# Two layers in one block: the first layer's low-rank B table is folded first and fetched a chunk at a time, and the second layer's first products move into the first layer's last chunk

## The chip, the cores and the metric

One core of one Trainium2 chip. The metric is the device time of one execution in microseconds (us); of several runs the median is given.

## The reference, cut to what matters

2048 tokens (64 batches of 32) of 512 features pass two layers; each batch picks one low-rank table (a LoRA slot) of 32 in the first layer and one of 16 in the second.

```python
x = x + ffn0(cond0(x, itok_B_0_23))
x = x + ffn1(cond1(x, itok_B_2_6))
# cond0: x @ W.T + b + 2 * (x @ A[slot]) @ B[slot]              rank 16
# ffn0:  take(x * channel_scale, q_perm) @ dequantize(qweight, scales, zeros).T + bias
# cond1: gate, up = x @ W_gate.T, x @ W_up.T     (1376 wide, each + 0.5 * low-rank)
#        (silu(gate) * up) @ W_down.T + 0.5 * low-rank
# ffn1:  rms-norm, three small projections, 50 Sinkhorn rounds on 4 x 4 matrices,
#        a mix of the 4 streams of 128 features and one 128 x 128 product
```

cond0 and ffn0 are both linear, so the kernel multiplies their weights once: G = W folded with the dequantized matrix Q (512 x 512), and the first layer's B table folded with Q (32 slots of 16 rows).

## The kernel before, in words

Every matrix product is made in fp16 with a high and a low part of each operand, three products for one (`PASSES`). ScalarE (ACT) writes the high part, VectorE (DVE) the low part.

**Two blocks.** The program is two `nc.Block()`s, one per layer. In a block each engine runs its own list of instructions in the order written; semaphores order engines among each other. Between the blocks all engines meet (the rows with L244 are the end of the first).

**First layer (L306 to L778).** Setup: Q is dequantized (`dequant`, L549), W and B come in by an indirect DMA, and TensorE (PE) folds: first G (L738, four slices k of 128 rows as they become ready), then a vector of constants (L744), then B (L753, four row blocks m). ACT and DVE take each B block out of PSUM as `bm16` and ACT stores it to the DRAM table `b0_tab` (L509, L513). `bm16` lies in `xs[:, 1]`, the second of two buffers for the split input, so that buffer's first user, `x_high(1)` (L451), waits until the four stores have landed (`wr_b0`).

Then four chunks c of 512 tokens (16 batches, 8 pairs of batches). Per chunk: `x_high`/`x_low` split x; `x_a` multiplies x with the chunk's 16 A slots, gathered into `a0f` (two buffers) by `gather_a` (L294), 16 DMAs of 32 KB; `x_a_parts`, `t_high`, `transposes` and `t_rows` mask, split and transpose the result into `t0_t`; `x_g` (L697) makes four 128 x 512 tiles with G, and `lora` (L715) adds to each the product of `t0_t` with the chunk's eight pair rows of `b0_tab`, which GpSimd (POOL) gathers into `b0g` by eight indirect DMAs (`gather_b`, L408). ACT's `out_up` (L486) takes a tile out of PSUM into one of three `o_sb` buffers (semaphore `o_up`) and POOL's `residual` (L418) adds it to x (semaphore `x1`); a fourth `out_up` waits for the `residual` of the first.

Beside this, 16 pieces k of second-layer weights are loaded by SP into four stages (`load_piece`), split by `piece_high(k)` on ACT and `piece_low(k)` on DVE; pieces 0 to 7 are low-rank tables that SP stores to DRAM (`store_table`), each waiting for the store two before it to free its buffer; pieces 8 to 15 stay on the chip as `wg` and `wu`. In the chunk loops these operations stand between `out_up`s on ACT (L520 to L537), so whatever ACT waits for there holds the chunk's later steps. A chunk's last steps on ACT are `out_up(c, 3)`, `x_high(c + 2)`, and then `t_rows(c + 1)`, which lets `lora(c + 1, 0)` go. SP's queue also holds chunks 2 and 3's `a0f` gathers, in fours behind `store_table` and `load_piece` (L347 to L352).

**Second layer (L780 on).** Eight steps of 256 tokens. Before the first: the splits of x (`split_x`, L978; L1360), `x_a(0, 0)` with the gathered `ag` (L1395), `take_a`, `a_high`, `low_a`, `a_rows` (L1409), and the gathers of `bg`; then `gate_up` (L1424, L1431), `down`, and from step 2 on the Sinkhorn rounds on DVE. The tail is more rounds and the mixing.

Of the kernel before, what the change touches and what calls it, by code (L numbers as in the profile page):

```python
# [32 lines left out]
SP_AG, SP_BG = 2, 2  # L33
# [43 lines left out]
def build(nc, a, out):  # L77
    ctx = ExitStack()
    with ctx:
        def maker(stack):  # L80
# [37 lines left out]
        pick = st("pick", [2 * KT, KT, P], F32)  # L118
        setup.close()
# [24 lines left out]
        bg = l1("bg", [P, G1, GU], F16)  # L144
        ag = l1("ag", [P, B1, 2, GUW], F16)
        xs1 = l1("xs1", [P, 2, 2, KT, C1], F16)
# [4 lines left out]
        yT = l1("yT", [P, T1, KT, P], F32)  # L151
# [3 lines left out]
        ta_f = l1("ta_f", [P, T1 * 2 * 4, RANK], F32)  # L155
        ta_s = l1("ta_s", [P, T1 * 2 * 4, RANK, 4], F16)
        ta_t = l1("ta_t", [P, 2, T1 * 2, P], F16)
# [37 lines left out]
        got_ag, got_ad, got_bg, got_bd, got_first_a, got_first_b = (  # L195
            ctx.enter_context(nc.semaphore(n))
            for n in "got_ag got_ad got_bg got_bd got_first_a got_first_b".split())
# [46 lines left out]
        with ExitStack() as sems0:  # L244
            def sem(name):
                return sems0.enter_context(nc.semaphore(name))
# [16 lines left out]
            got_a_pool = [sem(f"got_a_pool{p}") for p in range(2)]  # L263
            got_a_sp = [sem(f"got_a_sp{p}") for p in range(2)]
# [6 lines left out]

            block = sems0.enter_context(nc.Block())


# [18 lines left out]

            def gather_a(eng, c, batches, got):  # L294

                wait(eng, a_lo, c - 1)
                for b in range(*batches):
                    s = eng.value_load(slot0[0:1, c * B0 + b:c * B0 + b + 1], min_val=0, max_val=SLOTS0 - 1)
                    eng.dma_start(a0f[:, c % 2, b, :],
                                  a["a0"].rearrange("(s p) n -> s p n", p=P)[bass.ds(s, 1)]  # L300
                                  .rearrange("a p n -> (a p) n")).then_inc(got[c % 2], 16)

            def ring(n):
                return p_o[:, n % RING, :]

            @block.sync  # L306
            def _(sp):
# [47 lines left out]
                for dst, src in ((proj[:], a["proj"].rearrange("(t p) n -> p t n", p=P)),  # L355
                                 (base[:], a["base"].broadcast_to([P, NPROJ])),
                                 (gate[:, 0:1], a["gate"].broadcast_to([P, 1])),
# [4 lines left out]
                sp.wait_ge(s_lo, 2 * TABLES)  # L362
                sp.wait_ge(a_lo, N0)
                sp.wait_ge(z_ready, 4)
                sp.wait_ge(ld_small, 4 * 16)
                gather(sp, 0, (table_ag,), (0, SP_AG))
                gather(sp, 0, (table_bg,), (0, SP_BG))
                for s, n in ((ld_q, KT), (ld_const, 4), (ld_small, 4)):
                    sp.wait_ge(s, n * 16)

            @block.gpsimd
            def _(pool):
                pool.iota(shift4[:], [[0, 1]], base=0, channel_multiplier=4).then_inc(consts, 1)
                pool.memset(pick[:], 1.0).then_inc(pick_ready, 1)
                pool.wait_ge(pick_ready, 1)
                pool.affine_select(out=pick[:], in_=pick[:], compare_op=ALU.is_ge, fill=0.0, base=0,
                                   pattern=[[P, KT], [1, P]], channel_multiplier=-64).then_inc(pick_ready, 1)
                pool.wait_ge(pick_ready, 2)
                pool.affine_select(out=pick[:], in_=pick[:], compare_op=ALU.is_ge, fill=0.0, base=63,
                                   pattern=[[-P, KT], [-1, P]], channel_multiplier=64).then_inc(pick_ready, 1)  # L380
                pool.wait_ge(ld_perm, 16)
                for t in range(KT):
                    pool.indirect_dma_start(
                        out=wb_in[:, t, :], out_offset=None, in_=a["wb"],
                        in_offset=bass.IndirectOffsetOnAxis(ap=perm_i[:, t:t + 1], axis=0)).then_inc(ld_wb[t], 16)
# [17 lines left out]
                pool.memset(xT[:, :, TOK:TOK + C1], 0.0).then_inc(consts, 1)  # L403
                pool.wait_ge(ld_slot, 16)
                gather_a(pool, 0, (0, B0), got_a_pool)
                gather_a(pool, 1, (0, B0), got_a_pool)

                def gather_b(c, pairs):  # L408

                    wait(pool, o_ps, (c - 1) * KT)  # L410
                    for g in range(*pairs):
# [31 lines left out]
            def _(act):  # L443
# [7 lines left out]
                def x_high(c):  # L451
                    act.wait_ge(ld_x[c], 16)
                    wait(act, base_done, c - 1)
                    if c == 1:
                        act.wait_ge(wr_b0, KT * 16)
# [1182 lines left out]
```

## Time and profile before

| | us |
|---|---|
| median of 3 runs | 722.38 (721.61 to 727.52) |
| the profiled execution, its own time | 725.42 |
| its span, first to last instruction | 723.8 |
| first gate-up product of the second layer | 167.12 |

The span is what the rows below measure; 725.42 less 723.8 lies around it. A window row gives busy time of each engine in a stretch, then the mean TensorE clock granted there as a share of 2.4 GHz, the mean busy share of the 16 DMA engines, and GB/s. A timeline row is one group of like instructions, with the idle time before it and what ended that in brackets.

### The profile page before, as it was taken

Reading aid. Unit: us, or ns where it says so; the run is one execution under the profiler, and the core shown is the slowest. Engines: PE = TensorE matmul, PEld = TensorE weight load, DVE = VectorE, ACT = ScalarE, POOL = GpSimd, SP = SyncE. Lnnn points to the kernel's source line nnn. Section 1 sums busy time; section 2 is a strip of 40 time slices with the busy share of each in tenths; the row PEclk is TensorE's granted clock in tenths of the full one; section 3 lists DMA queues with packets and bytes.
Section 4 is the critical chain, followed back from the end, with each engine's and each line's share of the span. In section 5 each row is a group of like instructions: output and inputs, shape, how many; then the busy total and the mean of one; then the engine's idle time right before and its main releaser. Section 6 shows DMA issues by size and latency. Waiting matters only on the chain. (4 is left out here: it accounts for less than half of the span.)

```text
span 723.8 us, 17172 instructions
## 1 busy us (share of the span) xinstructions
PE 615.2 (85%) x5346; PEld 432.4 (60%) x5346; DVE 469.6 (65%) x2325; ACT 291.9 (40%) x675; POOL 182.4 (25%) x219
## 2 busy tenths in 40 slices
PE   6993485718999999999998999998999998799408
PEld 2452143316968968968966977975986984443103
DVE  4843646203322432885884885896698699699996
ACT  2524545204325314414423324422432433699307
POOL 6436858710310410410410410310320320000000
PEclk9997697957999999999999999999999999699858
DMA  8698775562452263253253245245226263311102
GB/s 279 246 302 280 233 254 171 123 171 48 139 138 73 61 158 96 61 153 101 62 145 110 56 113 141 54 116 144 55 68 172 52 201 119 122 59 46 44 0 87
DMA packets 76260, 91.43 MB, mean 126 GB/s; under 512 B 46796, under 2 KB 54092, under 8 KB 76180
## 3 DMA queue, kind: packets, MB, share of 16 engines
q1 hardware_dynamic: 69332, 76.13, 37.0%
q0 software_dynamic: 3584, 9.02, 4.0%
q10 hardware_dynamic: 3264, 5.24, 2.4%
q8 instruction: 46, 0.75, 0.4%
q14 instruction: 34, 0.28, 0.1%
HBM read 72.47 MB, written 17.89 MB: 125 GB/s over the span
## 5 line engine op out<-in xcount | busy, mean ns | idle before, releaser
L944 POOL TENSOR_TENSOR acts<-prod,acts 128x256 f16<-128x256 f32 (+1 forms) x88 | 60.7, 693 | 355.9 <-ACT acts L998 355.8
L1484 PE MATMUL p_y<-wd,acts 128*128 128x512 f16 (+1 forms) x528 | 119.1, 379 | 0.0
L1226 DVE TENSOR_TENSOR hr<-hr,inv 128x48 f32<-128x48 f32 (+1 forms) x588 | 108.9, 225 | 0.0
L1424 PE MATMUL p_gu<-xs,wg 128*128 128x256 f16 (+1 forms) x768 | 96.8, 277 | 5.3 <-issue 5.3
L1225 DVE RECIPROCAL inv<-sums 128x12 f32<-128x12 f32 (+1 forms) x588 | 98.2, 209 | 0.0
L1223 DVE TENSOR_REDUCE sums<-hr 128x12 f32<-128x48 f32 (+1 forms) x588 | 97.3, 206 | 0.6
L1424 PE MATMUL p_gu<-xs,wu 128*128 128x256 f16 (+1 forms) x768 | 95.7, 275 | 0.0
L1317 DVE SCALAR_TENSOR_TENSOR prod<-p_gu,sil 128x256 f32<-128x256 f32 x64 | 27.2, 425 | 95.9 <-ACT sil L1043 92.3
L1424 PEld LDWEIGHTS p_gu<-xs,wg 128*128 128x128 f16 (+1 forms) x768 | 75.0, 102 | 15.4 <-issue 6.9
L1484 PEld LDWEIGHTS p_y<-wd,acts 128*128 128x128 f16 (+1 forms) x528 | 50.3, 98 | 55.2
L1567 PE MATMUL p_y<-term,ident 128*128 128x512 f32 x104 | 56.3, 661 | 31.5 <-ACT term L1112 31.0
L1424 PEld LDWEIGHTS p_gu<-xs,wu 128*128 128x128 f16 (+1 forms) x768 | 72.7, 102 | 7.0
L1112 ACT ACTIVATE term<-xT,hg 128x128 f32<-128x128 f32 x192 | 57.3, 405 | 27.5 <-DVE hg L1281 27.5
L1567 PEld LDWEIGHTS p_y<-term,ident 128*128 128x128 f32 x104 | 19.5, 206 | 67.3 <-ACT term L1112 56.8
L1043 ACT ACTIVATE sil<-p_gu 128x256 f32<-128x256 f32 x64 | 24.6, 385 | 82.4 <-PE p_gu L1431 82.2
L998 ACT CAST acts<-prod 128x256 f16<-128x256 f32 (+1 forms) x88 | 35.1, 399 | 31.8 <-DVE prod L1317 31.7
L709 PE MATMUL p_o<-xs,g 128*128 128x512 f16 x192 | 46.9, 399 | 0.0
L412 POOL DMA_INDIRECT b0g<-b_tab,pair_row x32 | 41.5, 1298 | 12.8 <-issue 7.0
L1431 PE MATMUL p_gu<-ta_t,bg 128*128 128x64 f16 (+1 forms) x512 | 36.8, 195 | 0.0
L1431 PEld LDWEIGHTS p_gu<-ta_t,bg 128*128 128x128 f16 (+1 forms) x512 | 33.8, 102 | 2.7
L1424 PE MATMUL p_y<-xs,wu 128*128 128x256 f16 x288 | 35.4, 273 | 0.0
L1424 PE MATMUL p_y<-xs,wg 128*128 128x256 f16 x288 | 35.3, 272 | 0.0
(172 smaller groups left out, 876.4 us busy)
## 6 DMA issues: line engine op xcount, KB each, us to landing
bg<-b_tab SPq DMA_DIRECT2D x60, 344.0 KB, 4.8
ad<-a_tab SPq DMA_DIRECT2D x64, 88.0 KB, 2.4
ag<-a_tab SPq DMA_DIRECT2D x68, 64.0 KB, 2.3
xT<-in_xT SPq DMA_DIRECT2D x4, 1024.0 KB, 10.7
bd<-b_tab SPq DMA_DIRECT2D x64, 64.0 KB, 2.3
base_tok<-base_sb SPq DMA_DIRECT2D x14, 256.0 KB, 4.6
stage<-in_b1t SPq DMA_DIRECT2D x4, 816.0 KB, 9.3
b_tab<-tab_out SPq DMA_DIRECT2D x8, 408.0 KB, 4.1
```

Of the source, the lines that this page charges most:

```text
L412: pool.indirect_dma_start(out=b0g[:, c % 2, g, :], out_offset=None, in_=b0_tab.rearrange("s r h n -> (s r h) n"), in_offset=bass.IndirectO ...
L709: mm = nc.tensor.matmul(ring(2 * KT + c * KT + o), g16[:, sw, i, o * P:(o + 1) * P], xs[:, c % 2, sx, i, :], start=(n == 0 and i == 0), st ...
L944: pool.tensor_tensor(acts[0:m, 1, f, :], prod[0:m, (par * FT + f) % 2, :], acts[0:m, 0, f, :], ALU.subtract).then_inc(act_lo, 1)
L998: nc.scalar.copy(acts[0:m, 0, f, :], prod[0:m, (par * FT + f) % 2, :]).then_inc(act_hi, 1)
L1112: last = nc.scalar.activation(term[:, slot, i * P:(i + 1) * P], tail_y(t)[:, k * P:(k + 1) * P], ACT.Identity, scale=hg[:, t, 4 * i + k:4 ...
L1223: yield nc.vector.tensor_reduce(sums[:, tiles], h if rows else h.rearrange("p t i j -> p t j i"), AX.X, ALU.add)
L1225: yield nc.vector.reciprocal(inv[:, tiles], sums[:, tiles])
L1226: yield nc.vector.tensor_tensor(h, h, inv[:, tiles].unsqueeze(3 if rows else 2).broadcast_to(shape), ALU.mult)
L1424: nc.tensor.matmul(slot[0:m, tab, :], w[:, sw, i, f * P:f * P + m], xs1[:, par, sx, i, :], start=(k == 0 and i == 0), stop=(k == 2 and i = ...
L1431: mm = nc.tensor.matmul(slot[0:m, tab, at:at + PAIR], bg[:, 2 * t + g, col:col + m], ta_t[:, par, 2 * t + tab, (1 - g) * PAIR:(2 - g) * PAIR],
L1484: nc.tensor.matmul(p_y[:, t, :], acts[0:m, sx, i, t * P:(t + 1) * P], wd[0:m, sw, i, :], start=(i == 0 and k == 0), stop=False)
L1567: mm = nc.tensor.matmul(p_y[:, t % 2, :], ident32[:], term[:, (t * 4 + k) % TERMS, :], start=False, stop=(k == 3))
```

## The change

1. **One block.** Both layers' instructions of an engine now follow each other in one list; nothing makes all engines meet between them. Two waits stand in its place: SP waits for all 16 residuals before the second step's gathers, PE for 14 of 16 `out_up`s before the first gate-up.
2. **B first.** PE folds B during setup, slice by slice, and G after it; all four scale products come before the fold. `x_high(1)` and `x_low(1)` move ahead of G's last tile on ACT and DVE.
3. **B rows a chunk at a time.** POOL issues all eight gathers of a chunk together: chunks 0 and 1 at once, chunk c + 2 after the four residuals of chunk c.
4. **A rows.** A third buffer `a0x`; SP gathers chunk 1 and half of chunk 2 before its first table store, POOL the other half; chunk 3 goes in twos instead of chunks 2 and 3 in fours.
5. **Second layer's start.** SP gathers all eight `ag`, POOL four of eight `bg` after chunk 2's residuals. The first splits, `x_a(0, 0)`, `take_a`, `a_high`, `a_rows` are put inside chunk 3; the gate's exponential and ACT's table load stand before `t_rows(3)`. Buffers of the second layer are laid out anew.

```diff
+            def a0_rows(c):
+                return (a0f[:, 0], a0f[:, 1], a0x[:])[c % 3]
 # sync
+                gather_a(sp, 1, (0, B0), got_a_sp)
+                gather_a(sp, 2, (B0 // 2, B0), got_a_sp)
                 for k in range(TABLES):
...
-                    gather_a(sp, 2 + k // 4, (k % 4 * B0 // 4, (k % 4 + 1) * B0 // 4), got_a_sp)
+                    gather_a(sp, 3, (2 * k, 2 * k + 2), got_a_sp)
...
-                gather(sp, 0, (table_ag,), (0, SP_AG))
+                gather(sp, 0, (table_ag,))
+                sp.wait_ge(s_lo, 2 * TABLES)
                 gather(sp, 0, (table_bg,), (0, SP_BG))
...
+                sp.wait_ge(x1, N0 * KT)
 # gpsimd
-                gather_a(pool, 1, (0, B0), got_a_pool)
+                gather_a(pool, 2, (0, B0 // 2), got_a_pool)
...
+                gather_b(0)
+                gather_b(1)
+                for c in range(N0):
+                    for o in range(KT):
+                        residual(c, o)
+                    if c + 2 < N0:
+                        gather_b(c + 2)
+                    if c == N0 - 2:
...
+                        gather(pool, 0, (table_bg[:3] + (got_first_b,),), (SP_BG, G1))
 # scalar
                 for c in range(N0):
                     t_rows(c)
+                    if c == N0 - 1:
...
+                        split_x(0, 0)
...
+                    if c == N0 - 2:
+                        act.wait_ge(ld_const, 4 * 16)
+                        nc.scalar.activation(gsig[:, 0:1], gate[:, 0:1], ACT.Exp, scale=-1.0).then_inc(gate_e, 1)
+                        act.preload_act_table_set("silu_and_others")
 # tensor
+                    if c + 1 < N0:
+                        x_a0(c + 1)
+                    else:
+                        pe.wait_ge(t_f, N0)
+                        x_a(0, 0)
+                    x_g(c, 2)
+                    lora(c, 2)
+                    x_g(c, 3)
+                    if c == N0 - 1:
+                        a_rows(0)
+                    lora(c, 3)
+
+                pe.wait_ge(o_up, N0 * KT - 2)
```

PE from the last chunk's second `x_g` on, before (p_a and p_at are the second layer's first products, p_gu its first gate-up):

```order
L709 MATMUL p_o<-xs,g 128x512 x12
L723 MATMUL p_o<-t_t,b0g 128x64 x16
L709 MATMUL p_o<-xs,g 128x512 x12
L723 MATMUL p_o<-t_t,b0g 128x64 x8
L709 MATMUL p_o<-xs,g 128x512 x12
L723 MATMUL p_o<-t_t,b0g 128x64 x8
L244 UNCONDITIONAL_BRANCH
L1385 UNCONDITIONAL_BRANCH
L1395 MATMUL p_a<-ag,xs 128x128 x24
L1409 MATMUL p_at<-ident,ta_s 128x128 x8
L1424 MATMUL p_gu<-xs,wg 128x256 x12
```

The same place on PE in the changed kernel:

```order
L1485 MATMUL p_o<-xs,g 128x512 x12
L1499 MATMUL p_o<-t_t,b0g 128x64 x16
L1279 MATMUL p_a<-ag,xs 128x128 x24
L1485 MATMUL p_o<-xs,g 128x512 x12
L1499 MATMUL p_o<-t_t,b0g 128x64 x8
L1485 MATMUL p_o<-xs,g 128x512 x12
L1293 MATMUL p_at<-ident,ta_s 128x128 x8
L1499 MATMUL p_o<-t_t,b0g 128x64 x8
L1308 MATMUL p_gu<-xs,wg 128x256 x12
```

The two products of the second layer now stand among chunk 3's, and the branches between the blocks are gone.

POOL from its first b0g gather on (the TENSOR_TENSORs are residuals), before:

```order
L412 DMA b0g<-b_tab,pair_row 128x512 x10
L422 TENSOR_TENSOR xT<-xT,o_sb 128x512
L412 DMA b0g<-b_tab,pair_row 128x512 x2
L422 TENSOR_TENSOR xT<-xT,o_sb 128x512
L412 DMA b0g<-b_tab,pair_row 128x512 x2
L422 TENSOR_TENSOR xT<-xT,o_sb 128x512
```

The same place on POOL in the changed kernel, down to the first bg gather:

```order
L553 DMA b0g<-b_tab,pair_row 128x512 x16
L563 TENSOR_TENSOR xT<-xT,o_sb 128x512 x4
L553 DMA b0g<-b_tab,pair_row 128x512 x8
L563 TENSOR_TENSOR xT<-xT,o_sb 128x512 x4
L553 DMA b0g<-b_tab,pair_row 128x512 x8
L563 TENSOR_TENSOR xT<-xT,o_sb 128x512 x4
L201 UNCONDITIONAL_BRANCH
```

Gathers that alternated with residuals in twos now stand in eights ahead of or behind four residuals.

## Rows read from the trace of the kernel before

**Rows 1.** Windows: the first layer, the passage to the second, its steps.

```profile
5.00:142.00 137.00, 98.28 (x680) 50.02 (x681) 73.27 (x73) 58.91 (x68) 87.71 (x98) 0.86 0.72 240
142.00:167.00 25.00, 4.20 (x41) 3.53 (x39) 3.50 (x8) 3.71 (x6) 5.76 (x7) 0.55 0.62 153
167.00:620.00 453.00, 443.44 (x4478) 352.04 (x4479) 297.05 (x1576) 159.42 (x375) 85.41 (x104) 0.99 0.42 109
```

**Rows 2.** Timeline of PE from 32 to 173 us: start, duration, group.

```profile
32.47 0.99 PE L744 MATMUL p_t<-wb,wq 128*128 128x2 f16 x32
...
45.08 5.34 PE L709 MATMUL p_o<-xs,g 128*128 128x512 f16 x24
...
62.64 2.74 PE L665 MATMUL p_t<-a0g,xs 128*128 128x64 f16 x48 [6.59 <-DVE xs L584]
70.38 1.86 PE L723 MATMUL p_o<-t_t,b0g 128*128 128x64 f16 x32 [5.00 <-DMA b0g<-b_tab,pair_row]
...
90.69 1.01 PE L723 MATMUL p_o<-t_t,b0g 128*128 128x64 f16 x16 [10.74 <-DMA b0g<-b_tab,pair_row]
...
117.56 1.01 PE L723 MATMUL p_o<-t_t,b0g 128*128 128x64 f16 x16 [12.37 <-DMA b0g<-b_tab,pair_row]
...
134.73 1.01 PE L723 MATMUL p_o<-t_t,b0g 128*128 128x64 f16 x16 [2.46 <-DMA b0g<-b_tab,pair_row]
...
159.44 2.72 PE L1395 MATMUL p_a<-ag,xs 128*128 128x128 f16 x24 [17.00 <-DVE xs L1360]
...
167.12 2.72 PE L1424 MATMUL p_gu<-xs,wg 128*128 128x256 f16 x12 [0.72 <-issue]
...
172.27 1.47 PE L1424 MATMUL p_gu<-xs,wg 128*128 128x256 f16 x12
```

**Rows 3.** Timeline of ACT from 83 to 168 us.

```profile
83.51 1.56 ACT L445 ACTIVATE tab_out<-stage 128x1632 f16<-128x1632 f32 x1 [6.03 <-DMA b_tab<-tab_out]
...
87.34 0.57 ACT L472 COPY t_t<-p_tt 128x512 f16<-128x512 f16 x1
...
103.23 1.06 ACT L445 ACTIVATE a0g<-a0f 128x1024 f16<-128x1024 f32 x1 [7.48 <-DMA a0f<-in_a]
...
110.86 0.58 ACT L472 COPY t_t<-p_tt 128x512 f16<-128x512 f16 x1
...
167.04 1.28 ACT L1043 ACT_TABLE_LOAD   x1
```

**Rows 4.** Groups by line up to 167 us: busy, mean ns, idle before.

```profile
L412 POOL DMA_INDIRECT b0g<-b_tab,pair_row x32 | 41.5, 1298 | 12.8 <-issue 7.0 <-DMA b_tab<-xs 5.1
L422 POOL TENSOR_TENSOR xT<-xT,o_sb 128x512 f32<-128x512 f32 x16 | 24.1, 1517 | 10.4 <-ACT o_sb L489 10.2
L584 DVE TENSOR_TENSOR xs<-xT,xs 128x2048 f16<-128x2048 f32 x4 | 9.6, 2406 | 0.9 <-ACT xs L445 0.9
L445 ACT ACTIVATE xs<-xT 128x2048 f16<-128x2048 f32 x4 | 7.6, 1901 | 0.0
```

**Rows 5.** The gathers and residuals one by one: duration min/median/max, first and last start.

```profile
L412 POOL DMA_INDIRECT b0g<-b_tab,pair_row x32: 942/990/2837, 55.1 to 131.7; - x32
L422 POOL TENSOR_TENSOR xT<-xT,o_sb x16: 1252/1278/2488, 71.8 to 146.2; 128x512 f32<-128x512 f32 x16
```

**Rows 6.** DMA issues with median us to landing.

```profile
b_tab<-xs ACTq DMA_DIRECT2D x4, 256.0 KB, 7.3
```

**Rows 7.** Timeline of POOL: the first and the last of its four bg issues.

```profile
137.88 0.55 POOL L206 DMA_DIRECT2D bg<-b_tab  x1 [0.80 <-issue]
...
142.02 0.52 POOL L206 DMA_DIRECT2D bg<-b_tab  x1 [0.79 <-issue]
```

**Rows 8.** The tile bg from 130 to 170 us: its eight first gathers.

```profile
DMA to landing us min/median/max: 3.8/7.6/10.5
```

**Rows 9.** Window from the first table store to piece 7 on ACT.

```profile
34.00:83.50 49.50, 34.36 (x262) 18.29 (x260) 23.93 (x26) 19.21 (x23) 28.80 (x30) 0.86 0.80 264
```

**Rows 10.** Waits of the queue of SP up to 160 us: total, times, longest.

```profile
SPq L321 <- DVE tab_out L542: 19.9, 1, 19.9
```

More of the change, by code:

```diff
@@ L1087, in step, with hi, x_high @@
                                              accum_out=ssq[:, par, t:t + 1]).then_inc(y_up, 1)
+                def hi(out, in_, done, scale=SCALE):
+                    nc.scalar.activation(out, in_, ACT.Identity, scale=scale).then_inc(done, 1)
+                for t in range(KT):
+                    words = a["qT"][t * 16:(t + 1) * 16, :]
+                    act.dma_start(q[:, t, :], words.unsqueeze(1).broadcast_to([16, 8, D])).then_inc(ld_q, 16)
+                def x_high(c):
+                    act.wait_ge(ld_x[c], 16)
+                    wait(act, base_done, c - 1)
+                    if c == 1:
+                        act.wait_ge(wr_b0, KT * 16)
+                    hi(xs[:, c % 2, 0], xT[:, :, c * C0:(c + 1) * C0], x_hi, scale=1.0)
@@ new lines, in _, with store_b0 @@
+                x_high(0)
+                piece_high(0)
+                def store_b0(m):
+                    act.wait_ge(bm_lo, m + 1)
+                    act.dma_start(b0_tab[8 * m:8 * m + 8].rearrange("s r h n -> (s r) h n"),
+                                  bm16[:, :, m, :]).then_inc(wr_b0, 16)
+                act.wait_ge(bm_ps, 1)
+                for m in range(KT):
+                    hi(bm16[:, 0, m, :], ring(m), bm_hi, scale=INV)
+                    if m:
+                        store_b0(m - 1)
@@ new lines, in _ @@
+                a0_high(0)
+                store_b0(KT - 1)
+                piece_high(1)
+                for i in range(KT):
+                    if i == KT - 1:
+                        x_high(1)
+                    act.wait_ge(g_ps, i + 1)
+                    hi(g16[:, 0, i, :], ring(KT + i), g_hi, scale=INV)
+                t_high(0)
+                piece_high(2)
+                a0_high(1)
+                piece_high(3)
+                act.wait_ge(c_done, 2)
+                k = 4
@@ L1089, in _ @@
                 load_wd(0)
                 load_wd(1)
[L1091 to L1094 removed]
                 step(0, 0, first=True)
+                act.wait_ge(x1, 2 * KT)
                 step(1, 1)
+                act.wait_ge(x1, N0 * KT)
                 with act.Fori(1, N1 // 2) as s:
@@ new lines, in lora @@
+                def lora(c, o):
+                    if o == 0:
+                        pe.wait_ge(tt_sb, c + 1)
+                        pe.wait_ge(got_b[c % 2], (c // 2 + 1) * G0 * 16)
+                    for g in range(G0):
+                        cols = slice(g * PAIR, (g + 1) * PAIR)
+                        rows = slice((g ^ 1) * PAIR, ((g ^ 1) + 1) * PAIR)
+                        mm = nc.tensor.matmul(ring(2 * KT + c * KT + o)[:, cols], b0g[:, c % 2, g, o * P:(o + 1) * P],
+                                              t0_t[:, rows], start=False, stop=True, skip_group_check=True)
+                    mm.then_inc(o_ps, 1)
@@ new lines, in _ @@
+                pe.wait_ge(pick_ready, 3)
+                pe.wait_ge(ld_sz, 16)
+                for t in range(KT):
+                    scales_zeros(t)
+                for k in range(KT):
+                    pe.wait_ge(wq_lo, k + 1)
+                    pe.wait_ge(wb_lo, k + 1)
+                    for m in range(KT):
+                        for weights, moving, n in folded(k, D + m * P):
+                            mm = nc.tensor.matmul(ring(m), weights, moving, start=(k == 0 and n == 0),
+                                                  stop=(k == KT - 1 and n == 2))
@@ new lines, in _ @@
+                mm.then_inc(bm_ps, 1)
+                for o in range(KT):
+                    for part in range(2):
+                        for k in range(KT):
+                            mm = nc.tensor.matmul(p_t[:, o, 0:2], wq16[:, part, k, o * P:(o + 1) * P],
+                                                  wb16[:, :, k, 2 * D], start=(part == 0 and k == 0),
+                                                  stop=(part == 1 and k == KT - 1))
+                mm.then_inc(c_ps, 1)
+                for i in range(KT):
+                    if i >= 2:
+                        pe.wait_ge(bm_lo, i - 1)
+                    for k in range(KT):
+                        for weights, moving, n in folded(k, i * P):
+                            mm = nc.tensor.matmul(ring(KT + i), weights, moving, start=(k == 0 and n == 0),
+                                                  stop=(k == KT - 1 and n == 2))
+                    mm.then_inc(g_ps, 1)
@@ new lines, in _ @@
+                x_a0(0)
+                x_g(0, 0)
+                x_g(0, 1)
+                pe.wait_ge(consts, 6)
+                transposes(0)
+                x_g(0, 2)
+                x_g(0, 3)
+                x_a0(1)
+                for o in range(KT):
+                    lora(0, o)
+                for c in range(1, N0):
+                    x_g(c, 0)
+                    transposes(c)
+                    x_g(c, 1)
+                    lora(c, 0)
+                    lora(c, 1)
+                    if c + 1 < N0:
+                        x_a0(c + 1)
+                    else:
+                        pe.wait_ge(t_f, N0)
[3 more added lines that the diff above has]
+                    x_g(c, 3)
+                    if c == N0 - 1:
+                        a_rows(0)
+                    lora(c, 3)
```

820 lines of the change are left out of this document (349 added, 471 removed).

## The prediction, made before the changed kernel ran

> **What bounds the kernel now.** I read the windows first [rows 1]. From 167 to 620 us PE is busy 443.4 of 453 us at a granted clock of 0.99: the second layer is bound by PE, and the tail behind it by DVE's rounds, which the change leaves alone. From 5 to 142 us PE is busy 98.3 of 137 us, the 16 DMA engines 72%, and from 142 to 167 us PE has work for 4.2 of 25 us. So the question is one date: when does the first gate-up product start, now at 167.12 [rows 2]? What follows it moves with it.
>
> The timeline of PE shows where the first layer waits [rows 2]: 6.59 us for `x_low(1)`, and 5.00, 10.74, 12.37 and 2.46 us before the four chunks' first `lora`, each put down to the `b0g` gather; then 17.00 us between the blocks. The gather is only the last to come. ACT's timeline [rows 3] shows what is late just behind it: `t_rows(1)` runs at 87.34, after piece 7 had waited until 83.51 for a table store to land, and `lora(1, 0)` starts at 90.69; piece 9 stands behind `a_high(3)`, which waits until 103.23 for `a0f`, and `t_rows(2)` comes at 110.86. A gather that comes early therefore brings chunk 1 forward by some 3 us and chunk 2 by some 6, and not by the whole waits.
>
> **The change, step by step** (times are dates in the span).
>
> *Fold and first chunk.* B's fold takes G's place and should end about where G's ended, 32.5 [rows 2]. Four blocks go through ACT and DVE and are stored; I put the last store at 36.5 (estimate). Landing took 7.3 us [rows 6], so `wr_b0` at 44. Here the change adds a wait: `x_high(1)`, 1.9 us, and `x_low(1)`, 2.4 us [rows 4], now stand ahead of G's last tile, and behind them are that tile's low part and all of `x_g`. 44 + 1.9 + 2.4 + about 0.5 is 48.8 instead of 45.08: +3.7 (0 if the stores land at once). From there PE has 11.0 us (45.08 to 56.05, where the 6.59 us wait began) and `x_a(1)`, which took 2.74 after the wait [rows 2] and, as an estimate, 1.5 without one: `lora(0)` can start at 61.3. SP's 24 early gathers fall into the 19.9 us in which SP waited [rows 10] and cost nothing; without that cover they would hold back its first table store. POOL issues a gather every (41.5 + 7.0) / 32 = 1.52 us [rows 4]: eight from 44 on end at 56.2, and the nearest landings, 3.8 and 7.3 us [rows 6, 8], give 60 to 63.5. I take `lora(0)` at 61 instead of 70.38.
>
> *Chunk 1.* `lora(0)` to piece 7 on ACT took 13.1 us (70.38 to 83.51), a loop of split, store and landing. Piece 7 thus comes at 74.1 if that holds, at 83.5 if the queue of SP sets it. The DMA engines were 80% busy over 49.5 us from 34 on [rows 9], 39.6 us of work, so they alone could finish at 73.6. I take 77, nearer the loop, as the queue will be fuller. `t_rows(1)` ended 4.4 us after piece 7 began [rows 3]: `lora(1)` at 81.5. Chunk 1's gathers end at 44 + 16 x 1.52 = 68.3 and are there. What is late next is ACT.
>
> *Chunk 2.* `a_high(3)` came 19.7 us after piece 7, behind six loads and stores in the queue of SP; those are the same bytes, so 96.7. `t_rows(2)` ended 8.2 us after it [rows 3]: `lora(2)` at 105 instead of 117.56. `gather_b(2)` starts behind `residual(0, 3)`, about 81, and lands by 100.
>
> *Chunk 3.* Now POOL is late. `out_up(1, 3)` ends two operations before `t_rows(2)`, near 103; `residual(1, 3)` 1.52 us later [rows 4]; eight gathers 12.2 us: 116.7; `residual(2, 0)`: 118.2. Only then may `out_up(2, 3)` run, 0.7 us (estimate, near the 0.57 of `t_rows`), then the table load, 1.28 us [rows 3], and `t_rows(3)`, 0.6 us: 121. The load costs that 1.28 us here and saves it at 167.04. The gathers land between 120.5 and 124. I take `lora(3)` at 122 instead of 134.73.
>
> *The passage.* PE needs 7.7 us from there to the last `lora` (134.73 to 142.44), plus the moved `x_a(0, 0)`, at most 2.7 us [rows 2], and 1 us of transposes: 132.7 and a copy. On POOL three residuals end at 122.7, then four `bg` issues, which took 4.7 us (137.88 to 142.54 [rows 7]): 127.4; landing took 3.8 to 10.5, median 7.6 us [rows 8]: 135.0. So the last `bg` decides, and the first gate-up starts at 135. PE will have been idle about two us by then; I give no credit for a warmer start, of which the bounds are 0 and 2.5 us (twelve products took 2.72 us at 167.12 and 1.47 at 172.27 [rows 2], 1.25 us more, and gate and up are two such groups).
>
> *Behind it.* SP's second-step gathers now wait for the last residual instead of the meeting of the engines. They then start about as the gate-ups do, and the step before their first use holds 22 groups of gate and up products, far longer than a landing: cover enough. The weights of `down`, whose load ACT issues after the last `out_up`, have by an estimate some 10 us less ahead of the first gate-up, and the same products as cover. I put both at 0.
>
> **The sum.** 167.1 - 135 = 32 us. Of it 12.7 us come from the chunks (134.73 to 122) and 19.4 us from the passage (32.4 us from `lora(3)` to the first gate-up, now 13). From the profiled execution's 725.42 us that leaves 693.4; this execution is 3.0 us above the median of the runs, 722.38, and against that I forecast **690**. For the forecast's own range: piece 7 at 74.1 with the fast landing (3.8) and a warm start, 3 + 3.8 + 2.5 us less, gives 681; piece 7 at 83.5 and the slow landing, 6.5 + 2.9 us more, gives 700.
>
> **The rivals.**
>
> *The DMA engines hold the first layer where it is.* The chunks bring no byte less. If the queue of SP sets the dates, piece 7 stays at 83.5, `lora(3)` at 134.7, and only the passage gains: 134.7 + 7.7 + 2.7 + 1 = 146, and with all `bg` late 147. That is 20 us: 702. For it: the busy share of 0.80 in the stretch that must shrink [rows 9]. Against it: the rest of that stretch, 9.9 us, was idle, and ACT, DVE and PE waited for each other in it. The Trainium skill ("DMA: Bandwidth & Descriptors", Issuing engines are not separate DMA queues) says that DMAs from different engines share the same 16 DMA engines, so spreading issues saves only issue time; by that rule moving gathers from POOL to SP gives nothing, and the time would be this rival's. The share of 0.80 agrees with it in part.
>
> *POOL alone is the bound.* If no landing and no ACT wait holds POOL, its list runs through: 44 + 32 x 1.52 + 12 x 1.52 + 4.7 + 7.6 = 123.1, and with a warm start 46 us are saved: 676. For it: the long waits on `a0f` and the table store may shrink when the queue is less bunched. Against it: POOL's residuals need `out_up`s that stand behind pieces 7 and 9.
>
> *POOL's gathers are slowed by DVE, and the kernel gets slower.* Gathers lasted 0.94 to 2.84 us, residuals 1.25 to 2.49 [rows 5]. All 32 gathers and 12 residuals now stand in POOL's one line before `bg`, packed into the stretch in which DVE splits pieces. At the longest of each, with the 0.22 us of issue gap: 44 + 32 x 3.06 + 12 x 2.49 + 12.3 = 184, 17 us later than 167: 739. It decides from a mean of 2.5 us a gather, against 1.52 now. For it: the long ones lie beside DVE's work on SBUF operands. Against it: the median is 0.99. The Trainium skill ("SBUF — State Buffer", SBUF: two separate sides) says that DVE and GpSimd take a shared pair of ports as an exclusive lock, and that a DMA issued on GpSimd then cannot write its descriptors. The 0.94 and 2.84 us agree with it; were every gather caught, the time would be this rival's 739 instead of 690.
>
> **How the numbers follow.** The forecast has 0.72, the DMA rival 0.17, POOL alone 0.08, the slow gathers 0.03. The range for eight in ten goes from POOL alone at 676 to a little beyond the DMA rival at 702, for a sum of small delays in the setup: 676 to 706. About 1% (7 us) is what a measurement of this kernel can tell from no change. The first three cases are all faster by more: 0.97, of which I take 0.02 off for a delay in the first step that would eat most of the DMA rival's 20 us. Faster 0.95, within 1% 0.02, slower 0.03.
>
> **What would show it.** In the changed profile: `x_g(0, 0)` at about 48 and not 45; `lora` of the four chunks at 61, 81.5, 105 and 122; piece 7 on ACT at 77; no idle stretch over some 3 us between the last `lora` and the first gate-up, and that one put down to `bg`; the first gate-up at 135. A piece 7 still at 83 and a DMA share near 1 from 40 to 110 speak for the DMA rival, gathers of over 2 us on average for the last. The forecast is wrong if the first gate-up starts before 126 or after 145, or if the second layer, 556.7 us from there to the end of the span, has changed by more than 4 us.

## The result, and the profile after

The changed kernel took **692.32 us** (median of 4 runs, 689.50 to 697.65) against 722.39 us (4 runs, 721.61 to 727.52): a ratio of 0.958, 95% interval 0.954 to 0.962, so 30 us less. The forecast was 690, in a range of 676 to 706. The profiled execution took 689.84 us, its span 688.2. Against the profiled execution before (725.42) that is 35.6 us, and PE's timelines split it into three parts: `lora(3)` starts at 122.89 instead of 134.73 (11.8 us), the passage from there to the first gate-up product takes 11.9 us instead of 32.4 (20.5 us), and the second layer 553.4 instead of 556.7 (3.3 us). The pair of profiles shows 5.5 us more than the medians, since the profiled execution before took 3.0 us more than its median and the one after 2.5 us less.

PE's timeline of the changed kernel (start, duration, group; in brackets the idle time before it and what ended it) answers to [rows 2]:

```profile
45.31 5.35 PE L1485 MATMUL p_o<-xs,g 128*128 128x512 f16 x24 [1.43 <-DVE g L1123]
...
58.24 1.09 PE L1499 MATMUL p_o<-t_t,b0g 128*128 128x64 f16 x32 [0.55 <-DMA b0g<-b_tab,pair_row]
...
82.61 1.03 PE L1499 MATMUL p_o<-t_t,b0g 128*128 128x64 f16 x16 [7.53 <-ACT t_t L771]
...
100.52 0.64 PE L1499 MATMUL p_o<-t_t,b0g 128*128 128x64 f16 x16
...
122.89 1.03 PE L1499 MATMUL p_o<-t_t,b0g 128*128 128x64 f16 x16 [4.07 <-ACT t_t L771]
125.21 2.72 PE L1279 MATMUL p_a<-ag,xs 128*128 128x128 f16 x24 [1.28 <-issue]
...
134.77 1.47 PE L1308 MATMUL p_gu<-xs,wg 128*128 128x256 f16 x12 [0.64 <-ACT ta_t L641]
```

The waits for `b0g` are gone but for 0.55 us, and ACT's `t_rows` took their place: 7.53 and 4.07 us. The 17.00 us between the layers are gone, and the first gate products take 1.47 us, not 2.72: PE comes to them straight from other work.

What ACT waits for, in its timeline, answers to [rows 3]:

```profile
64.19 1.22 ACT L743 ACTIVATE tab_out<-stage 128x1216 f16<-128x1216 f32 x1 [7.80 <-DMA a_tab<-tab_out]
...
78.15 1.56 ACT L743 ACTIVATE tab_out<-stage 128x1632 f16<-128x1632 f32 x1 [4.18 <-DMA b_tab<-tab_out]
...
92.27 1.06 ACT L743 ACTIVATE a0g<-a0f 128x1024 f16<-128x1024 f32 x1 [2.77 <-DMA a0f<-in_a]
...
120.17 0.69 ACT L788 ACTIVATE o_sb<-p_o,cvec 128x512 f32<-128x512 f32 x1 [6.59 <-POOL xT L563]
...
120.96 1.28 ACT L852 ACT_TABLE_LOAD   x1
122.25 0.58 ACT L771 COPY t_t<-p_tt 128x512 f16<-128x512 f16 x1
```

The first two are pieces 4 and 7: both wait for a table store, so chunk 1 still hangs on the loop of split, store and landing. From 120.17 on stands the chain that the forecast named: `out_up(2, 3)` waits for POOL's residual, the table load follows, then `t_rows(3)`.

POOL's timeline shows why that residual is late:

```profile
40.96 1.04 POOL L553 DMA_INDIRECT b0g<-b_tab,pair_row  x1 [0.30 <-issue]
...
95.41 10.36 POOL L563 TENSOR_TENSOR xT<-xT,o_sb 128x512 f32<-128x512 f32 x4
105.92 2.14 POOL L553 DMA_INDIRECT b0g<-b_tab,pair_row  x1
...
117.83 0.95 POOL L553 DMA_INDIRECT b0g<-b_tab,pair_row  x1 [0.30 <-issue]
118.79 4.94 POOL L563 TENSOR_TENSOR xT<-xT,o_sb 128x512 f32<-128x512 f32 x4
...
126.64 0.51 POOL L206 DMA_DIRECT2D bg<-b_tab  x1 [0.78 <-issue]
```

From 80 to 124 us POOL runs without a gap worth naming. Chunk 1's four residuals take 10.36 us, 2.59 each, beside DVE's splits; chunk 2's, with those splits done, 1.24 each.

The windows of the same run (start:end, length, then busy time and instructions of PE, weight loads, DVE, ACT and POOL, granted clock, DMA share, GB/s), and SP's queue:

```profile
38.00:42.00 4.00, 4.00 (x20) 1.86 (x19) 3.40 (x4) 2.75 (x4) 2.47 (x4) 1.00 0.29 73
58.00:82.00 24.00, 8.32 (x64) 4.22 (x64) 9.84 (x8) 11.65 (x13) 11.14 (x8) 0.82 0.98 356
135.00:590.00 455.00, 442.06 (x4484) 351.14 (x4481) 299.19 (x1593) 159.94 (x382) 86.96 (x105) 0.99 0.43 113
```

```profile
35.18 8.03 SPq L310 DMA_DIRECT2D a0x<-in_a  x8
43.26 0.43 SPq L391 DMA_DIRECT2D a_tab<-tab_out  x1
```

The second layer is bound by PE as before. The DMA engines are full from 58 to 82 us and 29% busy from 38 to 42, while SP issues small gathers; its first table store waits behind them until 43.26.

### The profile page after: what moved, and what is told of

Its sections match the earlier page's. It is cut to its first block and busy times, and to the rows that moved or that the text cites. A ratio compares the mean times of both kernels' runs of the same rounds, so it can differ in the third digit from the quotient of the medians.

```text
span 688.2 us, 17162 instructions
## 1 busy us (share of the span) xinstructions
PE 608.6 (88%) x5346; PEld 429.8 (62%) x5346; DVE 468.8 (68%) x2325; ACT 292.0 (42%) x675; POOL 176.8 (26%) x207
## 5 line engine op out<-in xcount | busy, mean ns | idle before, releaser
L1308 PE MATMUL p_gu<-xs,wg 128*128 128x256 f16 (+1 forms) x768 | 94.4, 273 | 7.2 <-issue 6.6
L694 ACT ACTIVATE sil<-p_gu 128x256 f32<-128x256 f32 x64 | 24.6, 384 | 81.5 <-PE p_gu L1315 77.8
L553 POOL DMA_INDIRECT b0g<-b_tab,pair_row x32 | 38.0, 1189 | 9.4 <-issue 9.3
```

The lines of the kernel that those rows point to most:

```text
L553: pool.indirect_dma_start(out=b0g[:, c % 2, g, :], out_offset=None, in_=b0_tab.rearrange("s r h n -> (s r h) n"), in_offset=bass.IndirectO ...
L1308: nc.tensor.matmul(slot[0:m, tab, :], w[:, sw, i, f * P:f * P + m], xs1[:, par, sx, i, :], start=(k == 0 and i == 0), stop=(k == 2 and i = ...
```

## The experiments

All dates are those of the profiles; the second layer, from first gate-up to the end of the span, was 552 to 555.5 us long in each, so the date of the first gate-up says where an edit acts. It is the date of one execution, though. The unedited kernel was profiled twice, with its first gate-up at 134.77 and 138.53 (the second profile stands under the `bg` gathers), so a difference of less than 4 us from the first profile does not show an effect. Nor do the times tell most edits from the changed kernel: its ratio to the kernel before was 0.958 and, in the repeat, 0.960, and the edits that undo or move one part gave 0.953 to 0.966. The highest two, both 0.966, are the second layer's products behind chunk 3 and `bg` on ACT; their intervals still overlap the changed kernel's, and only the latter's runs all lie above its ten.

### What each part of the change is worth

**The second layer's first products behind chunk 3 again.**

```
 ACT, after the chunk loop:
+    act.wait_ge(x1, N0 * KT)
+    split_x(0, 0); a_high(0); a_rows(0, 0)     # were in chunk 3
 DVE: first_low()  and  PE: x_a(0, 0), a_rows(0)   likewise
```

> The changed kernel with one part undone: the second layer's first split, first products and transposes stand behind chunk 3 again, and ACT's split waits for the last residual (x1 at 16); the bg issues, the table load and the chunks stay as changed. My theory (the passage gain comes from doing these beside chunk 3, PE is then the only thing between the last first-layer lora and the first gate-up): lora of chunk 3 stays at 122 to 124, last lora at about 131, then residual 1.3, split 1.05 and 1.23, x_a 2.7, masks and splits 3.1, transposes 0.5, copy 0.6 in a row: first gate-up at 141 to 146, 7 to 11 us later than 134.8, plus up to 2.5 us for a cold first group: median 700 to 705. Rival (the gain came from the dropped boundary between the blocks alone): the products are short and only moved, first gate-up at 136 to 139, median 694 to 697. Rival of the prediction (the last bg gather decides anyway): bg has landed by about 134, so it can not hold a gate-up at 141; PE would be put down to bg.

Measured: 697.99 us (696.62 to 698.49).

```profile
125.55 4.93 POOL L563 TENSOR_TENSOR xT<-xT,o_sb 128x512 f32<-128x512 f32 x4
```

```profile
130.52 1.04 ACT L629 CAST xs<-xT 128x1024 f16<-128x1024 f32 x1 [2.23 <-POOL xT L563]
```

```profile
121.28 0.64 PE L1496 MATMUL p_o<-t_t,b0g 128*128 128x64 f16 x16 [0.59 <-ACT t_t L771]
...
140.82 2.72 PE L1305 MATMUL p_gu<-xs,wg 128*128 128x256 f16 x12 [0.88 <-ACT ta_t L641]
```

The first gate-up comes 6.1 us later, and its first products take 2.72 us again. That lies a little under the span of my theory, above the rival's. The split starts 0.04 us after the last residual; before the change, where the blocks met, POOL's residuals ended at 147.47 and its next instruction stood at 155.94:

```profile
142.55 4.92 POOL L422 TENSOR_TENSOR xT<-xT,o_sb 128x512 f32<-128x512 f32 x4
155.94 0.11 POOL L921 MEMSET eye<- 128x16 f32 x1 [8.47 <-POOLq L244]
```

So of the passage's 20.5 us, 7.7 are these products (19.5 us from `lora(3)` to the first gate-up here, 11.9 in the changed kernel; 16.9 in its second profile, where `bg` was last), and the meeting of the engines accounts for 8.5 by the trace of before; no run has the two blocks back alone. Most of the rest, 3.5 us, lies between `lora(3)` and the last residual (12.7 us before, 9.2 here), where POOL issued four `ag` gathers before the change. `bg` decided nothing here.

**G folded first again** (PE, ACT and DVE in the old order, `x_high(1)` behind `t_rows(0)`).

```
-    fold B -> bm16, four stores;  fold G -> g16
+    fold G -> g16;  fold B -> bm16, four stores
```

> The changed kernel with G folded first again, then B, and the second chunk's split of x behind t_rows(0) as before; all the rest as changed. Fold in a row theory (every date hangs on the B table): the table lands at about 55 instead of 41, lora of chunk 0 at 70 to 72, and all later dates move by the same 12 us: lora of chunk 3 at 135, median 703 to 705. My theory (behind chunk 0 the first layer waits for table stores on busy DMA engines, so most of the 12 us is eaten by chunk 1): lora of chunk 0 at 70 to 72, piece 7 on ACT at 80 to 84 instead of 78.2, POOL's line 5 us later, lora of chunk 3 at 126 to 129, median 695 to 699.

Measured: 694.12 us (693.06 to 696.24). PE, then ACT:

```profile
69.58 1.87 PE L1500 MATMUL p_o<-t_t,b0g 128*128 128x64 f16 x32 [7.14 <-DMA b0g<-b_tab,pair_row]
...
127.25 1.04 PE L1500 MATMUL p_o<-t_t,b0g 128*128 128x64 f16 x16 [4.08 <-ACT t_t L771]
```

```profile
82.52 1.56 ACT L743 ACTIVATE tab_out<-stage 128x1632 f16<-128x1632 f32 x1 [5.85 <-DMA b_tab<-tab_out]
```

11.3 us at chunk 0 are 4.4 at piece 7 and 4.4 at chunk 3, within half a us of the dates my theory gave (the median is 1 us below its span). Most of what the early B table brings is waiting time of chunk 0. From `lora(0)` to piece 7 it is 12.9 us here, as in the kernel before (13.1), but 19.9 in the changed kernel: with `lora(0)` early, something else sets piece 7.

**The gathers in twos again.**

```
-    for o: residual(c, o)          then gather_b(c + 2)
+    for o: gather_b(c + 1, two of eight); residual(c, o)
```

> The changed kernel with the gathers of B rows in twos between the residuals, as before the change, from chunk 1 on; chunk 0's eight, the fold order and all the rest as changed. Theory of the change (what chunks 1 to 3 waited for is the gather): lora of chunks 1 to 3 each wait 3 to 10 us for b0g again, lora of chunk 3 at 128 to 133, median 698 to 702. My theory (the gather was only the last of several to come, and POOL's line is as long in either order): lora of chunk 1 within 1 us of 82.6, of chunk 2 3 to 5 us later than 100.5, of chunk 3 at 119 to 125, median 690 to 695.

Measured: 695.19 us (692.70 to 697.81).

```profile
85.55 1.01 PE L1499 MATMUL p_o<-t_t,b0g 128*128 128x64 f16 x16 [10.92 <-DMA b0g<-b_tab,pair_row]
...
110.83 1.01 PE L1499 MATMUL p_o<-t_t,b0g 128*128 128x64 f16 x16 [9.90 <-DMA b0g<-b_tab,pair_row]
...
130.83 1.01 PE L1499 MATMUL p_o<-t_t,b0g 128*128 128x64 f16 x16 [5.30 <-DMA b0g<-b_tab,pair_row]
```

On the dates I was wrong: chunk 3 is 7.9 us later, as the theory of the change has it, and the first gate-up 6.5 (141.23). From piece 7 to `lora(3)` it is 52.3 us, against 44.7 and 44.6 in the two profiles of the changed kernel. In twos the last gathers of a chunk stand behind the previous chunk's third residual, and that waits for ACT; a whole chunk ahead, they don't. The time doesn't show it: the profile is of the slowest of four runs (692.70 to 697.81), and the median is 2.9 us above the changed kernel's first and level with its repeat (695.11).

### What holds the first layer now

**Chunk 2's gathers ahead of chunk 0's residuals.**

```
     gather_b(0); gather_b(1)
+    gather_b(2)                      # was behind residual(0, 3)
     for c in range(N0): residual(c, 0..3); ...
```

> The changed kernel with the eight gathers of chunk 2 issued right behind those of chunk 1, ahead of the residuals of chunk 0, where POOL idled for about 16 us between 62.5 and 80.4. Theory POOL (from 80 to 120 POOL's line of residuals and gathers sets lora of chunk 3): the eight gathers (12 us) leave the packed stretch, residuals of chunk 1 are done by about 100, gathers of chunk 3 end near 112, lora of chunk 3 at 116 to 119 instead of 122.9 (PE's own line does not allow less than about 118): median 685 to 689. Theory DMA (the queue decides through the whole first layer): the early gathers compete with the table stores, piece 7 comes 1 to 3 us later than 78.2 and lora of chunk 3 stays at 122 to 125: median 692 to 695.

Measured: 689.84 us (689.31 to 690.68). ACT's piece 7, then PE:

```profile
80.71 1.56 ACT L744 ACTIVATE tab_out<-stage 128x1632 f16<-128x1632 f32 x1 [3.67 <-DMA b_tab<-tab_out]
```

```profile
120.79 0.64 PE L1500 MATMUL p_o<-t_t,b0g 128*128 128x64 f16 x16 [0.59 <-ACT t_t L772]
...
135.62 1.47 PE L1309 MATMUL p_gu<-xs,wg 128*128 128x256 f16 x12 [3.25 <-DMA bg<-b_tab]
```

Both theories hold a part: piece 7 is 2.6 us later, as the DMA theory said (1.3 of it stood already at the first `x_g`, 46.59 against 45.31), and with POOL's line relieved `lora(3)` follows piece 7 after 40.1 us instead of 44.7. Then `bg` is last, as the forecast had it, and takes the gain back.

**The loads of x, and SP's early gathers.** Three moves in SP's queue:

```
 x_late:   load_x(2), load_x(3) at k = 3, 7 instead of 1, 5
 x_early:  load_x(2) among the early gathers, load_x(3) at k = 7
 sp_back:  chunk 2's eight gathers behind store_table(1) and (2)
```

> The changed kernel with the loads of x for chunks 2 and 3 (1 MB each) issued by SP two table pieces later. From 58 to 82 us the DMA engines are 98% busy, and ACT waits 7.8 us for a table store before piece 4. Theory DMA order (the bytes ahead of a store in the engines set its landing): piece 4 at 61 to 62 instead of 64.2, piece 7 at 74 to 77 instead of 78.2, lora of chunk 1 at 79 to 81 instead of 82.6; behind it POOL's line moves with the last residual of chunk 0: lora of chunk 3 at 119 to 122, median 688 to 691. Rival (the same bytes stand in the way later): piece 4 earlier, piece 7 not, no change within 1 us; or x for chunk 2 is late at its split (80.2) and the kernel 2 to 4 us slower.

> The changed kernel with one move undone: SP's eight early A gathers for chunk 2 stand behind its first table stores again (four behind the second, four behind the third); its sixteen for chunk 1 stay early. In the changed kernel SP issues its first table store at 43.3 us where the table was split at 29.3, and the DMA engines are 30% busy from 29 to 34 and from 38 to 42 us, and 90 to 100% from 46 to 82. Theory (the early gathers were not free: they hold the table stores back, and the bytes that could have moved before 43 stand in the full stretch): first store at 34 to 37, second at 40 to 42 instead of 47.3, piece 3 on ACT at 49 to 51 instead of 54.4, piece 7 at 74 to 77 instead of 78.2, lora of chunk 1 at 79 to 81; lora of chunk 3 follows with POOL's line at 119 to 122; median 688 to 691. The prediction's rival reading (the early gathers cost nothing): same dates within 1 us, median 691 to 693; or the gathers for chunk 2 come late to their split (68.3) and it is slower.

> The changed kernel with the load of x for chunk 2 (1 MB) issued among SP's early gathers at about 37 us instead of 49, and that for chunk 3 behind the last table store instead of at 76. Theory (the stretch from 46 to 82 us is bound by the bytes of the DMA engines, 98% busy, and a byte that moves in the idle 38 to 42 us shortens it): piece 4 on ACT at 61 to 62 instead of 64.2, piece 7 at 75 to 76 instead of 78.2, lora of chunk 1 at 79.5 to 80.5, lora of chunk 3 at 120 to 121; median 689 to 691. Rival (the loop of split, store and landing sets piece 7, not the bytes): piece 7 at 78 to 79, median 691 to 693.

Measured: 693.34 (692.73 to 695.49), 692.89 (687.97 to 697.00) and 691.03 us (689.35 to 691.55). Pieces 4 and 7 of `sp_back`, then piece 7 of `x_early`, on ACT:

```profile
59.12 1.22 ACT L744 ACTIVATE tab_out<-stage 128x1216 f16<-128x1216 f32 x1 [2.39 <-DMA a_tab<-tab_out]
...
77.69 1.56 ACT L744 ACTIVATE tab_out<-stage 128x1632 f16<-128x1632 f32 x1 [3.59 <-DMA b_tab<-tab_out]
```

```profile
77.24 1.56 ACT L745 ACTIVATE tab_out<-stage 128x1632 f16<-128x1632 f32 x1 [4.44 <-DMA b_tab<-tab_out]
```

Piece 4 came at 59.9, 59.1 and 62.0 instead of 64.2, piece 7 at 77.95, 77.69 and 77.24 instead of 78.15. The second profile of the unedited kernel has them at 63.86 and 77.11. So piece 4 moves with these edits, and at piece 7 no effect is shown: 1 MB less in the full stretch was to bring 2 to 3 us, and the three dates lie between those of the unedited kernel. What sets piece 7 when `lora(0)` is early stays open.

The early gathers did hold the first store back, by 9 us (34.52 in `sp_back`), and that cost nothing that can be measured. Holding it back also had a use: in `sp_back`, with that store out early, the B table's own stores landed in 5.4 us (median) instead of 2.9, `x_high(1)` waited for them on ACT,

```profile
44.00 1.91 ACT L744 ACTIVATE xs<-xT 128x2048 f16<-128x2048 f32 x1 [2.61 <-DMA b_tab<-xs]
```

and `x_g(0, 0)` came at 48.89 instead of 45.31, the 48.8 of the prediction's sum.

### The bg gathers

**All eight on SP.**

```
-    SP_BG = 2          (POOL: gather of pairs SP_BG to G1)
+    SP_BG = 4          (POOL: none)
```

> The changed kernel with all eight bg gathers on SP and none on POOL. My reading (PE's own products set the passage: from 122.9 to the first gate-up at 134.8 PE is idle for 1.9 us, bg had landed 1 us before, and SP with 1.3 us an issue feeds the DMA engines, which are 100% busy from 120 to 132, as well as both): lora of chunk 3 at 122 to 124, first gate-up 11.5 to 13 us behind it, median 691 to 694. The prediction's reading (POOL's issues and the last bg decide): POOL's residuals of chunk 3 come 3 to 4 us earlier, and with bg from one queue the last lands 2 us earlier or later; first gate-up moves with it, 132 to 133 or 136 to 138.

**The changed kernel once more**, with no edit.

> The changed kernel once more, beside the kernels of this call. My theory (what varies from run to run is how POOL's residuals and DVE's splits fall together, not the passage): piece 7 at 77 to 79, lora of chunk 3 at 121 to 124, first gate-up 11.5 to 12.5 us behind it, the second layer 552 to 555.5 us long, median 690 to 694. Rival (the first measurement was a lucky or an unlucky one): lora of chunk 3 more than 3 us away from 122.9, median under 688 or over 696.

**POOL's four on ACT**, behind its last split of the up weights.

```
 ACT, chunk 2, o == 3, behind piece_high(15):
+    act.wait_ge(wr_tab[1], ...); act.wait_ge(s_lo, 16)
+    gather(act, 0, bg, pairs 2 and 3)      # was on POOL
     out_up(2, 3)
```

> The changed kernel with POOL's four bg issues moved to ACT, behind its last split of the up weights, where ACT idled for 6.6 us. Theory PE (in the changed kernel the last bg landed about 1 us before PE could use it, so PE's line decides and bg stands right behind it): last bg lands by 128 to 131, but lora of chunk 3 stays at 122 to 124 and the first gate-up at 134 to 136, median 691 to 694. The prediction's reading (the last bg decides): the first gate-up comes 2 to 4 us earlier relative to lora of chunk 3, that is 8 to 10 us behind it instead of 11.9.

Measured: 694.24 (692.03 to 700.91), 695.11 (693.51 to 698.57, 6 runs) and 700.16 us (699.03 to 702.68). The second profile of the unedited kernel helps to read all three. PE, ACT, DVE and POOL in it:

```profile
121.67 0.63 PE L1499 MATMUL p_o<-t_t,b0g 128*128 128x64 f16 x16
...
138.53 2.72 PE L1308 MATMUL p_gu<-xs,wg 128*128 128x256 f16 x12 [7.17 <-DMA bg<-b_tab]
```

```profile
119.28 0.59 ACT L771 COPY t_t<-p_tt 128x512 f16<-128x512 f16 x1 [0.72 <-PE p_tt L1457]
```

```profile
93.10 5.42 DVE L1123 SCALAR_TENSOR_TENSOR a0g<-a0f,a0g 128x1024 f16<-128x1024 f32 x1 [3.30 <-ACT a0g L743]
...
112.11 5.50 DVE L1123 SCALAR_TENSOR_TENSOR wu<-stage,wu 128x1376 f16<-128x1376 f32 x1
...
120.11 1.58 DVE L1123 SCALAR_TENSOR_TENSOR wu<-stage,wu 128x1376 f16<-128x1376 f32 x1
```

```profile
92.73 0.95 POOL L553 DMA_INDIRECT b0g<-b_tab,pair_row  x1 [0.30 <-issue]
93.69 3.75 POOL L563 TENSOR_TENSOR xT<-xT,o_sb 128x512 f32<-128x512 f32 x3
```

and DVE in the first profile at the same place:

```profile
94.60 1.59 DVE L1123 SCALAR_TENSOR_TENSOR wu<-stage,wu 128x1376 f16<-128x1376 f32 x1
96.41 2.36 DVE L1123 SCALAR_TENSOR_TENSOR wg<-stage,wg 128x1376 f16<-128x1376 f32 x1 [0.22 <-ACT wg L743]
...
113.88 1.58 DVE L1123 SCALAR_TENSOR_TENSOR wu<-stage,wu 128x1376 f16<-128x1376 f32 x1
```

In the first profile POOL's residuals waited for DVE (2.59 us each), and DVE's last split ended at 115.5. In the second three of the four residuals ran at 1.25 each, one DVE operation of 1.2 us took 5.42 and one of 1.6 took 5.50, and the last split ended at 121.7. `bg` lies where the pieces were staged and may only start then, on SP at 122.6 instead of 117.6 (there behind `ag`); POOL's four started at 123.3 and 123.7. All eight landed in 7.9 us (median) instead of 5.2; so `bg` came last, and the first gate-up 3.8 us later, though `lora(3)` was 1.2 us earlier. That `lora(3)` waited for nothing: with the residuals early, `out_up(2, 3)` ran at 116.49, `t_rows(3)` waited for PE, and PE's own line set the date.

The other two profiles fell the second way too, and show what hangs on it. With all eight on SP the issues run from 123.2 to 134.7, and the first gate-up had waited 12.76 us for `bg`:

```profile
144.70 2.72 PE L1302 MATMUL p_gu<-xs,wg 128*128 128x256 f16 x12 [12.76 <-DMA bg<-b_tab]
```

In this course my reading that one queue does as well is wrong: 21.5 us from first issue to first use, against 15.9 in the second profile of the unedited kernel. But the profile is of the slowest of its four runs, two of the others took 692, and the median is no worse than the repeat's, so that one queue costs time is not shown. On ACT the four issues wait for the last split, and `t_rows(3)` waits behind them:

```profile
122.43 5.10 ACTq L206 DMA_DIRECT2D bg<-b_tab  x4
...
128.57 1.28 ACT L852 ACT_TABLE_LOAD   x1
129.86 0.59 ACT L766 COPY t_t<-p_tt 128x512 f16<-128x512 f16 x1
```

`lora(3)` stood at 130.50 and the first gate-up at 143.53: neither theory had seen that an issue which waits holds the whole engine.

### Moves together

```
 best_a:  x_early, bg on ACT, and exponential and table load ahead of out_up(2, 3)
 best_b:  best_a and gather_b(2) behind gather_b(1)
```

> Three moves together: x for chunk 2 loaded at about 37 us and for chunk 3 behind the tables, POOL's four bg issues on ACT, and ACT's gate exponential and table load ahead of the last out_up of chunk 2 instead of behind it (beside the wait for POOL). Theory (table load 1.3 to 1.5 us on the path to t_rows(3), bg the near limit behind PE): lora of chunk 3 at 119 to 121, last bg landed by 131, first gate-up at 131 to 133, median 687.5 to 690.5. Rival (POOL and PE hold lora of chunk 3 anyway, and the issues on ACT take the place of the load): first gate-up at 134 to 136, median 691 to 694.

> The same three moves and the gathers of chunk 2 right behind those of chunk 1. Theory (POOL's packed line is what holds lora of chunk 3, once bg and the table load are out of the way PE's own line is next): lora of chunk 3 at 117.5 to 120, first gate-up at 129 to 132, median 686 to 689. Rival (the early gathers push the table stores, piece 7 2 to 3 us later, as when they were moved alone, and eat it): lora of chunk 3 at 120.5 to 122.5, first gate-up at 132 to 134.5, median 689 to 692.

Measured: 695.13 us (691.25 to 699.42, 5 runs; a sixth took 704.53) and 691.74 us (690.30 to 696.45, 6 runs). In both profiles the table load stood early (114.3 and 114.5), but ACT's `bg` issues from 117.3 to 122.4 put `t_rows(3)` at 123.2 and 123.4; first gate-up at 137.40 and 135.99. The issues took the place of the load, as the first rival said, and by more than it said. Chunk 2's early gathers alone (0.955 of the time before, 0.949 to 0.960) and x loaded early (0.953, 0.950 to 0.955) have the lowest ratios seen, although in both profiles `bg` was last; their intervals overlap or touch the changed kernel's (0.958, and 0.956 to 0.964 in the repeat), so a faster version is not shown.

## Why the prediction was right, point by point

- **What bounds it, and the sum.** Right: the time follows the first gate-up, forecast at 135, found at 134.77 and 138.53. The gain forecast from the chunks was 12.7 us (11.8 found in the first profile, 13.1 in the second), from the passage 19.4 (20.5 and 15.5).
- **Fold and first chunk.** The added wait of `x_g(0, 0)` was to cost 3.7 us and cost 0.2: the last store went out near 35.3 and `x_high(1)` ran at 40.42 without a wait, so the table was there by then, not at 44; the stores landed in 2.9 us where the 7.3 of [rows 6] had been taken. `lora(0)` came at 58.24 (forecast 61).
- **SP's early gathers "cost nothing".** The step was wrong as written: they are 24 issues of 1.1 to 1.4 us (13.2 to 43.2), and the first store went out 14 us after its split had ended. Without half a chunk of them piece 2 still came no earlier on ACT (50.28 against 47.19, `sp_back`), and the added wait of the bullet above did come there (48.89).
- **Chunk 1.** 78.15 for piece 7 (forecast 77), 82.61 for `lora(1)` (81.5). The number was right, partly by luck: `lora(0)` came 2.8 us early, and from there to piece 7 it took 19.9 us, not the 13.1 of the loop. The 0.98 of the DMA engines from 58 to 82 us shows them full, as the rival has it; that they set piece 7 is not shown (`x_late`, `x_early`).
- **Chunk 2.** `a_high(3)` at 92.27 instead of 96.7, `lora(2)` at 100.52 instead of 105: the 19.7 us behind piece 7 [rows 3] shrank to 14.1, likely because SP's queue now holds two gathers in a round instead of four; no run tests that.
- **Chunk 3.** 122.89 against 122, partly by two errors that cancel: `out_up(1, 3)` came at 97.52, not 103, but the four residuals behind it took 10.36 us, not 1.52 each. The names are right for this profile (residual, gathers, residual, table load), and the 1.28 us of the load stand where they were put. In the second profile, with `lora(3)` at 121.67, PE's own line set the date, which the forecast did not name.
- **The passage.** 11.9 us, forecast 13. The forecast put the end down to `bg` at 135.0; in the first profile PE's own line ended at 134.1 and `bg` had landed, so the step "the last `bg` decides" fails there; in the second `bg` was last, 3.5 us later than forecast. It is a draw of two lines, and the forecast named the right two. The terms of PE's line add up to 133.4, not the 132.7 written, which changes nothing in the sum.
- **The rivals.** The DMA rival (702) was right on the share and wrong on what follows: chunk 3 hung on POOL. POOL alone (676) failed on ACT's waits. The slow gathers (739): gathers averaged 1.19 us (1.30 in [rows 4]), but the residuals and DVE's splits slowed each other, which no term had. The prediction's sentence on descriptors leaves out a condition of the place that it cites: the Trainium skill ("SBUF — State Buffer", SBUF: two separate sides) tells it of DVE operations in a 2-port mode. The gather of 2.84 us at 82.87 ran beside a DVE operation of another kind, `x_low(2)` with two SBUF inputs (82.11 to 84.87).
- **Second layer.** 553.4 us against 556.7, inside the 4 us allowed. 2.3 of the 3.3 are the warm start, for which I gave no credit: the first gate and up take 2.85 us to the next gate product, not 5.15. In the second profile, where PE waited for `bg`, they take 4.83, and the second layer 554.3.

## What to carry to other kernels

Date the one event that everything later moves with, and follow the line behind each wait until you find what is late next: the waits that a profile shows are shorter or longer than what their removal brings. An engine that runs its list in order passes any wait on to all that stands behind it, so moving an issue to an idle engine only helps if what it waits for is early. Where two engines contend for SBUF, profile twice: one kernel can take two courses, here with first gate-ups 3.8 us apart, and a smaller difference between single profiles of two kernels does not show an effect.

## What was not expected of the hardware

In these profiles DVE and POOL operations that each read two SBUF operands slow each other, and not evenly. In one profile residuals of 1.25 us took 2.59 each and DVE's splits 2.36 to 3.36; in another the residuals kept their 1.25 and one DVE operation of 1.23 us took 5.42, ending behind three residuals that had started after it. The Trainium skill ("SBUF — State Buffer", SBUF: two separate sides) says that the one that starts first has the shared ports for its whole instruction, and the other blocks. That the two exclude each other agrees with the numbers. Whether the first to start wins is open: the DVE operation began, by the profile, 0.6 us ahead of the first residual, but a gather of POOL was then still running (92.73 to 93.68), and the residuals followed it without a gap. No run separates the two readings; in the first profile the same DVE operation, begun at 93.36 beside a gather that ended at 93.45, took its normal 1.23 us. That this difference also makes the spread of the ten runs of the changed kernel (689.5 to 698.6 us) is likely, but only two of them were profiled.

Four `bg` issues on each of two engines against eight on one made 5.6 us in one profile each (15.9 against 21.5 us from the first issue to the first use), with the time of issue 5.4 against 11.5. The Trainium skill ("DMA: Bandwidth & Descriptors", Issuing engines are not separate DMA queues) says that more issuing engines save only issue time; that agrees, but the saving was not small here: a quarter of the time from first issue to first use.
